# A state-space kernel's fill matmuls: tiles of 64 rows by 128 columns in place of 64 by 64

### Which function is being tuned?

```python
x = x + 0.5 * ffn(layernorm(x))          # quantised linear layer, 256 x 256
x = x + attn(layernorm(x))               # 16 batches, 512 positions, 256 channels
x = x + 0.5 * ffn(layernorm(x))

def attn(x):                             # a selective state space, N = 16 states a channel
    Bm, Cm = split(x @ W_in + b_in)
    dt = clip(softplus((x @ W_dt1 + b_dt1) @ W_dt2 + b_dt2), 1e-7, 1e6)
    tmp = A * dt[..., None]
    A_bar = exp(tmp)
    B_barX = expm1(tmp) / tmp * dt[..., None] * Bm[:, :, None, :] * x[..., None]
    h = scan over positions of  h = A_bar * h + B_barX
    return sum(h * Cm[:, :, None, :], axis=-1) + D * x
```

### Which lines change?

A fill step issues one matmul of 64 rows by 128 columns where it issued two of 64 by 64. A half state's 128 partitions are now 128 channels in a row (they were two runs of 64), so the loads of `A`, of the second dt weight and of its bias, the write of the skip weight and the output side of the y transposes change their order with it. The `reduce` matmuls stay 64 by 64.

```diff
--- before.py
+++ after.py
@@ -230,7 +230,7 @@
         reduced = sem("reduced")
 
         FFN_WEIGHTS = 16 * 2
-        WEIGHTS = 16 * 11
+        WEIGHTS = 16 * 13
         CONSTS = 8
         IDENT_DONE = CONSTS + 2
         DVE_BIAS = 1
@@ -307,20 +307,20 @@
             ]:
                 sp.dma_start(dst, src).then_inc(ffn_weights_in, 16)
             load(1)
-            for c in range(2):
-                for dst, src in [
-                    (a_sb[half(c), :, :], A[0, 0].rearrange("(c k q) n -> c q k n", c=2, k=2)[c]),
-                    (w_skip[32 * c + NSTATE:32 * c + NSTATE + 1, :], D.rearrange("(a n) -> a n", a=1)),
-                ]:
-                    sp.dma_start(dst, src).then_inc(weights_in, 16)
+            for r in range(2):
+                sp.dma_start(w_skip[32 * r + NSTATE:32 * r + NSTATE + 1, :], D.rearrange("(a n) -> a n", a=1)
+                             ).then_inc(weights_in, 16)
+                for k in range(2):
+                    sp.dma_start(b_dt[half(r), k:k + 1], b_dt2[r * P + k * Q:r * P + (k + 1) * Q]
+                                 .rearrange("(p a) -> p a", a=1)).then_inc(weights_in, 16)
             for dst, src in [
+                (a_sb[:, :, :], A[0, 0].rearrange("(k p) n -> p k n", k=HALVES)),
                 (w_ch[:, :, 0:RANK], W_dt1.rearrange("(a p) n -> p a n", p=P)),
                 (w_ch[:, :, RANK:CH], W_in.rearrange("(a p) n -> p a n", p=P)),
                 (b_ch[0:RANK, :], b_dt1.rearrange("(r a) -> r a", a=1)),
                 (b_ch[RANK:CH, :], b_in.rearrange("(r a) -> r a", a=1)),
-                (w_dt2[:, :], W_dt2),
-                (b_dt[:, 0:1], b_dt2[0:P].rearrange("(p a) -> p a", a=1)),
-                (b_dt[:, 1:2], b_dt2[P:DM].rearrange("(p a) -> p a", a=1)),
+                (w_dt2[:, 0:P].rearrange("n (r q) -> n r q", r=2), W_dt2.rearrange("n (r k q) -> n k r q", r=2, k=2)[:, 0]),
+                (w_dt2[:, P:DM].rearrange("n (r q) -> n r q", r=2), W_dt2.rearrange("n (r k q) -> n k r q", r=2, k=2)[:, 1]),
             ]:
                 sp.dma_start(dst, src).then_inc(weights_in, 16)
             load(2)
@@ -486,9 +486,8 @@
                 act.wait_ge(setup_pe, 2)
                 for r in range(2):
                     part = slice(32 * r, 32 * r + NSTATE)
-                    nc.scalar.activation(w_skip[part, :].rearrange("n (c k q) -> n k c q", c=2, k=2),
-                                         y_acc[1][part, 0:DM].rearrange("n (k c q) -> n k c q", c=2, k=2),
-                                         ACT.Copy, scale=-1.0).then_inc(setup_act, 1)
+                    nc.scalar.activation(w_skip[part, :], y_acc[1][part, 0:DM], ACT.Copy,
+                                         scale=-1.0).then_inc(setup_act, 1)
 
             def root(norm, low, high, k, rows):
 
@@ -1021,8 +1020,8 @@
                     k = take((f"yT{pair}", c))
                     for j in range(2):
                         for a in range(HALVES):
-                            last = nc.tensor.transpose(scratch[k][:, j * DM + a * P:j * DM + (a + 1) * P],
-                                                       y_sb[:, a, cols(2 * pair + j)], ident[:, :])
+                            rows = scratch[k][:, j * DM:(j + 1) * DM].rearrange("p (h r q) -> p r h q", h=2, r=2)
+                            last = nc.tensor.transpose(rows[:, a], y_sb[:, a, cols(2 * pair + j)], ident[:, :])
                     last.then_inc(scratch_filled[k], 1)
 
             def fill_step(step):
@@ -1040,12 +1039,10 @@
                             pe.wait_ge(step_ready[g], (TILES if g < 1 else TILES * C_GROUP) * (c + 1))
                         low = (2 * j + r) * Q
                         width = SPAN if low + SPAN <= SEQ else Q
-                        for h in range(2):
-                            last = nc.tensor.matmul(drive[at % 2][half(h), k, low:low + width],
-                                                    z[half(r), c % 2, j, h * P + k * Q:h * P + (k + 1) * Q],
-                                                    step_in[half(r), g, j, m, 0:width],
-                                                    start=r == 0 and j == 0, stop=r == 1 and j == TILES - 1,
-                                                    skip_group_check=True)
+                        last = nc.tensor.matmul(drive[at % 2][:, k, low:low + width], z[half(r), c % 2, j, cols(k)],
+                                                step_in[half(r), g, j, m, 0:width],
+                                                start=r == 0 and j == 0, stop=r == 1 and j == TILES - 1,
+                                                skip_group_check=True)
                 last.then_inc(fill_steps, 1)
 
             def reduce(at):
```

### What did one profiled run look like?

The page is one execution under the profiler, slowest core; times in us unless marked ns, Lnnn a source line. Parts: engine busy times, 40 slices in busy tenths (PEclk is TensorE's granted clock), DMA queues, the critical chain, the costliest instruction groups (busy, mean ns, idle before and its releaser), DMA issues.

```text
span 1041.3 us, 47781 instructions
## 1 busy us (share of the span) xinstructions
PE 958.1 (92%) x20737; PEld 607.7 (58%) x20737; DVE 862.3 (83%) x1207; ACT 797.5 (77%) x1831; POOL 821.2 (79%) x884
## 2 busy tenths in 40 slices
PE   8879899899999999999999999999999999998886
PEld 7555555556566565656555565656556565655555
DVE  6258887979889797989979797988978798897783
ACT  2478777896978889787888888787877879877631
POOL 2229787977979798887879798897879889789890
PEclk9989999998999999999999999999999999998999
DMA  2203122312313232121323222221323132122211
GB/s 63 103 2 105 53 96 84 124 63 85 105 42 126 84 125 83 64 104 54 117 82 125 83 84 86 104 105 42 126 83 123 46 104 85 50 101 82 103 43 41
DMA packets 28579, 88.03 MB, mean 85 GB/s; under 512 B 3090, under 2 KB 19924, under 8 KB 20180
## 3 DMA queue, kind: packets, MB, share of 16 engines
q1 hardware_dynamic: 28372, 85.00, 22.9%
HBM read 76.07 MB, written 8.91 MB: 82 GB/s over the span
## 4 chain that ended last, share of the span: by engine, by line
PE 81%; DVE 9%; issue 7%; ACT 2%; POOL 0%; DVEq 0%; POOLq 0%
PE drive L1044 26%; PE y_acc L1059 20%; PE scratch L943 10%; PE scratch L987 6%; PE scratch L926 5%; DVE state L831 4%; PE scratch L964 3%; PE scratch L957 3%; PE scratch L1013 2%; PE scratch L939 2%; PE y_acc L915 2%; PE scratch L1024 2%; DVE scratch L690 2%; DVE x L794 1%; PE scratch L1000 1%
## 5 line engine op out<-in xcount | busy, mean ns | idle before, releaser
L431 POOL TENSOR_TENSOR state<-state,c_sb 128x512 f32<-128x512 f32 x512 | 637.8, 1279 | 44.0 <-DVE state L831 43.4
L831 DVE TENSOR_TENSOR_SCAN state<-drive,decay 128x512 f32<-128x512 f32 x512 | 590.2, 1204 | 25.5 <-PE drive L1044 22.4
L1044 PEld LDWEIGHTS drive<-step_in,z 64*64 64x64 f32 x16384 | 320.9, 137 | 264.0 <-issue 176.6
L1044 PE MATMUL drive<-step_in,z 64*64 64x65 f32 (+1 forms) x16384 | 359.8, 225 | 45.7 <-issue 31.6
L585 ACT ACTIVATE decay<-dt_sb,a_sb 128x512 f32<-128x512 f32 x512 | 345.9, 713 | 21.5 <-DVE state L831 15.1
L1059 PE MATMUL y_acc<-state,diag_inv_a 64*64 64x512 f32 x2048 | 278.6, 610 | 2.2 <-issue 2.2
L575 ACT ACTIVATE step_in<-diff,bc_rows 128x65 f32<-128x65 f32 x768 | 202.4, 339 | 10.0 <-PE drive L1044 10.0
L943 PE MATMUL scratch<-w_ffnT,f_deqT 128*128 128x256 f32 x512 | 130.7, 399 | 0.0
L530 ACT ACTIVATE f_deqT<-scratch 128x512 f32<-128x512 f32 x64 | 34.8, 594 | 96.5 <-PE scratch L926 96.5
L943 PEld LDWEIGHTS scratch<-w_ffnT,f_deqT 128*128 128x128 f32 x512 | 93.9, 193 | 25.5 <-issue 14.9
L396 POOL TENSOR_TENSOR f_rows<-f_code,f_scale 128x1024 f32<-128x1024 fp8e4 x31 | 59.3, 1913 | 60.5 <-DVE f_code L699 60.3
(11 more groups left out here) (112 smaller groups left out, 852.6 us busy)
## 6 DMA issues: line engine op xcount, KB each, us to landing
c_sb<-c_rows SPq DMA_DIRECT2D x64, 1024.0 KB, 4.9
x_in<-x SPq DMA_DIRECT2D x16, 512.0 KB, 6.3
out<-x SPq DMA_DIRECT2D x16, 512.0 KB, 3.4
c_rows<-ch_sb SPq DMA_DIRECT2D x16, 32.0 KB, 2.5
w_rows<-weight SPq DMA_DIRECT2D x1, 256.0 KB, 4.1
bias_raw<-bias SPq DMA_DIRECT2D x1, 128.0 KB, 5.3
w_ch<-W_dt SPq DMA_DIRECT2D x1, 64.0 KB
w_dt<-W_dt SPq DMA_DIRECT2D x1, 64.0 KB
```

What stands on the lines that cost most here:

```text
L431: nc.gpsimd.tensor_tensor(state[:, at % STATES, k], state[:, at % STATES, k], c_sb[:, g % 2, n % C_GROUP], ALU.mult).then_inc(products, 1)
L831: nc.vector.tensor_tensor_scan(state[:, at % STATES, k], drive[at % 2][:, k], decay[:, at % DECAYS, k], 0.0, ALU.add, ALU.mult).then_inc(s ...
L1044: last = nc.tensor.matmul(drive[at % 2][half(h), k, low:low + width], z[half(r), c % 2, j, h * P + k * Q:h * P + (k + 1) * Q], step_in[hal ...
```

### How fast was the old version?

| what | before |
|---|---|
| median of 3 executions | 1043.07 us (1039.46 to 1043.3) |
| profiled execution, its time and its span | 1043.2 us, 1041.3 us |
| TensorE matmuls busy (PE) | 958.1 us, 92% of the span |
| TensorE weight loads busy (PEld) | 607.7 us, 58% |
| VectorE, ScalarE, GpSimd busy | 862.3, 797.5, 821.2 us |
| chain that ended last | PE 81%, of it the fill line (L1044) 26% and `reduce` (L1059) 20% |
| fill, one weight load of 64 rows by 64 columns | 137 ns, 16384 of them |
| `project_dt` (L964), one weight load of 64 rows by 128 columns | 184 ns, 64 of them |

### Did it help?

Change in run time: +19.6%.

The changed kernel takes 1251.38 us (median of 5, 1250.54 to 1272.04) where the kernel before took 1043.3 us in the same comparison: a ratio of 1.196, 95% interval 1.190 to 1.203.

The account below looks back on a forecast made before the run. TensorE was taken to bound the kernel: 1043 us, plus 195 for wider loads, plus 45 for changes of form, less 20 from idle gaps, gave about 1260 us, 8 times in 10 between 1170 and 1330.

Parts of the forecast that it names:

- TensorE as the limit: Whole kernel: TensorE, busy 92% of the span, bounds it, so a fill step's cost on TensorE comes through to the end.
- the rival named in the prediction: Fill step: issue rate, not loading, limits; half the instructions save 100 us, about 990 us total; faster by over 0.5%: 0.06.
- Load term: Fill step: eight 128-column loads a tile take about 0.91 us against 0.52, 0.38 us more in 512 half steps, 195 us.
- Term of the changes of form: Between fill and 64 by 64 reduce: some 400 more changes of tile form at 0.11 us each, 45 us.
- Give-back: TensorE's few idle gaps: they take back some 20 us of the added time.

### Why the prediction held, and which of its terms were off

**What bounds the kernel.** The prediction took TensorE as the limit, so that what a fill step costs would come through to the end. Near the changed kernel it did: with weights of 128 columns in place of 96 the kernel lost 110.9 us, 0.217 us in each of 512 half steps, about as much as one step grew (0.83 to 1.03 or 1.04 us). Nearer to the kernel before it did so in part: from 66 to 96 columns the kernel lost 75.2 us, 0.147 us a half step, where the step grew by 0.20, as TensorE's idle time took some of it.

**The main cause.** The change doubles the width of each of the fill's weight loads, and in each tile eight of them still follow one another, so a fill step into a reduce takes 1.03 us where it took 0.52. Halving the count of matmuls shortens nothing that the kernel waits for. Before, 32 loads of 64 columns passed in 0.56 us, though one is shown with 137 ns: four tiles load side by side, eight loads each. After, two tiles do eight loads each of 128 columns, and the 16 take 0.97 us. With the weights cut from 128 to 66 columns, and form, count, streams and changes of form left alone, the kernel took 1065.3 us in place of 1251.4: 186 of the 208 us lost are the width of the loads. At that width 16 loads took 0.56 us, as long as the 32 loads of 64 columns did, and a fill step into a group of its own form took 0.53 us, about as long as before (0.52). So the rival named in the prediction, that the rate of issue is the limit and half the instructions save 100 us, is wrong: issue was not what the step waited for.

The Trainium skill, "TensorE: Matmul & The Clock Gate", section "LDWEIGHTS (loading the stationary operand)", says that a load's time goes by its columns and not by its rows, P / 1.2 ns for P columns. The runs agree on the slope: 0.83 us at 96 columns less 0.63 at 66 is 0.20 us for 8 loads of 30 columns, 0.83 ns a column. The length that the profile shows for one load is longer, in the mean 138 ns at 66 columns and 162 at 96, so here that time is the distance from one load of a tile to the next and not a load's own length.

**Load term, slightly too small.** The prediction put 0.38 us more in each of 512 half steps, 195 us, from two loads of this width that began 0.106 us apart in another matmul. From 66 to 128 columns the step grew by 0.40 to 0.41 us (0.63 to 1.03 or 1.04), about 207 us before any idle time is given back.

**Term of the changes of form, slightly too small too.** The prediction took 0.11 us for each of 400 changes, 45 us. A fill into a reduce, with the loads at 66 columns, took 0.63 us against 0.52 before, 0.11 more. A reduce into a fill took 1.02 against 0.86, 0.16 more, because the first weights are not loaded until the reduce has drained (the load engine idle for 0.81 us); the timeline has some 200 of these where the prediction counted about 150. The Trainium skill, "TensorEngine Tiling (Array Packing)", section "Key Properties", has it that a change of the tiling mode, not of the tile, drains the array, and these times agree. With weights of 66 columns, which leaves all these changes in, TensorE's busy time grew from 958.1 to 1011.1 us, by 53 us, which also holds two columns more a load. Only 22 us of it show in the total (1065.3 against 1043.3; 25 by the ratio of 1.0237 to the executions of the kernel before that ran beside it), because TensorE's idle time fell from 83.2 to 51.5 us. No run took the changes of form away alone at full width.

**Give-back, too small.** The prediction had 20 us of TensorE's idle time taken back. Before, TensorE was idle for 83.2 us of its span (1041.3 less 958.1); in the profiled execution after, for 31.5 (1270.3 less 1238.8): 52 us. Where TensorE had waited before, the scan and GpSimd now wait for it. So the terms as measured are 207 and 53 less 52, or 208 us, where the prediction had 195 and 45 less 20, or 220. That the total, 1251 us, came so close to the predicted 1260 is in part luck: two losses that were together some 20 us too small met a give-back some 32 us too small.

**What might have cost and did not.** With the tile put back to 64 by 64 and the new order of the channels, loads and y transposes kept, the kernel took 1042.8 us, ratio 1.0016 to before (0.9982 to 1.0051). With full weights and streams cut from 65 to 33 columns a fill step still took 1.01 us at full clock, against 1.03 or 1.04, so that two tiles stream where four did is not the loss either.

### What carries over to other kernels?

Count a tiled matmul's time in each tile, not in instructions: eight loads and eight streams stay eight in each tile when two tiles are merged into a wider one. Here the load of 128 columns set the pace, and halving the stream beside it changed the step by 0.02 to 0.03 us. With f32 weights and a stream of 65 columns, narrow tiles that load side by side beat wide ones, 1043 us to 1251. That merging would cost less with a stream longer than the wider load is an inference that no run here tried. A second form of tile between hot groups also stops the loads of the next group from running ahead; read that from the idle time before the first load (0.81 us here, of which 0.16 us came through from start to start).

### What did the runs show that was not expected?

With streams of 33 columns, TensorE's granted clock fell from 1.00 (2.4 GHz) to about half (1.2 GHz) in mid run, in stretches where the engine is shown as busy without a gap: 0.52 in a stretch of 20 us with 20.00 us busy, and 115 matmuls where the stretch before it had 223. The kernel with streams of 65 columns has two such falls in the middle of its profiled execution: 0.50 over 792 to 808 us and over 1164 to 1184, with TensorE busy for 15.93 of 16 and 19.93 of 20 us. Its three executions of about 1251 us had a mean clock of 0.979 or 0.980, those with 33 columns 0.922 to 0.930. So the kernel with less work in each matmul took 52 us longer, 1303.1 against 1251.4, though its fill step at full clock was the shorter one. What exactly brings the clock down was not tried.

The change cut the program from 47781 to 31399 instructions. With loads of nearly the old width (66 columns for 64) that showed no gain: a fill step into a group of its own form took 0.53 us against 0.52, and the kernel, with the changes of form, 1065.3 us against 1043.3.
